# Graph network kernel: edge lists on two queues, bias added by PE, a shorter inverse root

**Trace summary.** The page is one execution under the profiler, slowest core; times in us unless marked ns, Lnnn a source line. Parts: engine busy times, 40 slices in busy tenths (PEclk is TensorE's granted clock), DMA queues, the critical chain, the costliest instruction groups (busy, mean ns, idle before and its releaser), DMA issues.

```text
span 2754.0 us, 45427 instructions
## 1 busy us (share of the span) xinstructions
PE 2166.8 (79%) x7689; PEld 1300.0 (47%) x7690; DVE 1636.5 (59%) x5784; ACT 371.2 (13%) x765; POOL 1515.0 (55%) x1591
## 2 busy tenths in 40 slices
PE   1667976777988888788888897988888868877665
PEld 0345444666544555433445564344455534444543
DVE  3988249788544567523455674345566624457677
ACT  0554320232000111100001110000011100000000
POOL 1000033000777777477777774777777567777772
PEclk9888985899778899956789997577899965667787
DMA  4000241000334444333344442334444343334341
GB/s 154 3 0 0 107 159 42 0 0 0 105 113 128 135 143 151 105 105 105 120 127 144 143 152 90 105 113 128 127 143 149 122 143 105 105 105 120 104 121 49
DMA packets 103156, 280.46 MB, mean 102 GB/s; under 512 B 27612, under 2 KB 38986, under 8 KB 102734
## 3 DMA queue, kind: packets, MB, share of 16 engines
q0 software_dynamic: 75264, 205.62, 25.5%
q10 hardware_dynamic: 17878, 62.19, 5.9%
q1 hardware_dynamic: 9848, 10.82, 1.3%
HBM read 219.61 MB, written 58.91 MB: 101 GB/s over the span
## 4 chain that ended last, share of the span: by engine, by line
PE 44%; DVE 15%; issue 13%; DMA 10%; POOL 10%; DVEq 4%; ACT 1%; POOLq 1%; SPq 1%; ACTq 0%
PE acc L464 25%; POOL ring L276 10%; DMA ring<-h_rows,idx 9%; PE hp L373 7%; PE pw L373 6%; DVE S L896 2%; PE acc L455 2%; DVE ring L746 1%; DVE hot_s L869 1%; DVE hot_n L869 1%; PE pw L349 1%; DVE S L919 1%; PE tr L362 1%; ACT XT L499 1%; POOLq L185 1%
## 5 line engine op out<-in xcount | busy, mean ns | idle before, releaser
L276 POOL DMA_INDIRECT ring<-h_rows,idx x1568 | 1507.3, 961 | 1189.2 <-issue 906.7
L464 PE MATMUL acc<-ring,S 128*128 x3712 | 1269.6, 477 | 250.9 <-SPq L229 137.3
L464 PEld LDWEIGHTS acc<-ring,S 128*128 128x128 f32 x3712 | 752.0, 225 | 744.8 <-issue 673.9
L919 DVE TENSOR_SCALAR S<-iota,ecol 128x128 f32<-128x128 f32 x1856 | 609.8, 370 | 791.0 <-PE acc L464 696.3
L373 PE MATMUL hp<-wts,XT 128*128 (+1 forms) x416 | 215.1, 665 | 22.4 <-ACT XT L499 22.4
L373 PE MATMUL pw<-wts,XT 128*128 (+1 forms) x384 | 204.6, 682 | 20.3 <-ACT XT L499 20.3
L869 DVE TENSOR_TENSOR hot_s<-iota,place 128x400 bf16<-128x400 f32 x196 | 112.4, 574 | 99.4 <-PE acc L416 84.7
L557 ACT ACTIVATE work<-work 128x256 f32<-128x256 f32 x100 | 41.7, 417 | 942.1 <-DVE work L949 931.6
L455 PE MATMUL acc<-wts,XT 128*128 (+1 forms) x400 | 122.5, 434 | 45.9 <-issue 39.2
L373 PEld LDWEIGHTS hp<-wts,XT 128*128 128x128 f32 x416 | 84.4, 214 | 122.3 <-issue 122.3
L373 PEld LDWEIGHTS pw<-wts,XT 128*128 128x128 f32 x384 | 80.1, 220 | 116.3 <-issue 116.3
(11 more groups left out here) (213 smaller groups left out, 1398.6 us busy)
## 6 DMA issues: line engine op xcount, KB each, us to landing
h_rows<-hst ACTq DMA_DIRECT2D x100, 512.0 KB
ring<-h_rows,idx POOLq DMA_INDIRECT x1568, 2.7
wts<-weights SPq DMA_DIRECT2D x32, 128.0 KB, 2.7
x_rows<-X ACTq DMA_DIRECT2D x1, 3200.0 KB, 10.1
wts<-x_rows ACTq DMA_DIRECT2D x1, 3200.0 KB, 12.6
X<-x SPq DMA_DIRECT2D x1, 3072.0 KB
out<-X ACTq DMA_DIRECT2D x2, 1024.0 KB
wts<-roots SPq DMA_DIRECT2D x8, 128.0 KB, 2.9
```

What stands on the lines that cost most here:

```text
L276: pool.indirect_dma_start(ring[:, k, :], None, h_gather, bass.IndirectOffsetOnAxis(ap=idx[:, g * J + j:g * J + j + 1], axis=0)).then_inc(l ...
L464: nc.tensor.matmul(accs[t % 2][:, 0:D], S[:, at * J + j, :], ring[:, bass.ds((c + j) % SLOTS, 1), :].rearrange("p a d -> p (a d)"), start= ...
L919: v.tensor_scalar(S[:, at * J + j, :], iota[:, t * P:(t + 1) * P], dst_c[:, bass.ds(c + j, 1)], inv_c[:, bass.ds(c + j, 1)], ALU.is_equal, ...
```

**Old kernel.**

| | us |
|---|---|
| median of 3 runs | 2757.57 (2754.5 to 2757.97) |
| profiled execution | 2755.74 |
| its span | 2754.0 |
| PE busy | 2166.8 (79%) |
| DVE busy | 1636.5 (59%) |
| POOL busy | 1515.0 (55%) |
| ACT busy | 371.2 (13%) |

**Task.**

```
W = zeros(256, 256); W[src, dst] = edge_weight        # of indices under 256
x = layernorm(x + x @ W)
X = x
for l in range(4):
    h   = einsum('ni,rio->rno', X, weights[l])        # 4 relations
    agg = segment_sum(h[etype, src] * inv_deg, dst)   # inv_deg of (dst, etype)
    out = agg + X @ roots[l] + biases[l]
    out = (out - mean(out)) * rsqrt(var(out) + 1e-5) * gamma[l] + beta[l]
    X   = elu(out) + X
out = layernorm(x + X)
```

**Modification.**

- **Lists.** Each list is loaded as 96 rows, one row and the rest of 336. dst and types are issued by SP, src, weights and then the two loads of nxt_i by ACT, ahead of its wait for the tables.
- **Bias.** PE adds ones (one row) times the bias row to the bank right after the root product. y is no longer made; bn_stats and z2 read the bank, and y_ready is raised by z2.
- **Inverse root.** The variance is halved with eps in one operation, the guess is taken from these bits in one more, with its sign negative, and a step is two operations: half*r*r, then (that - 1.5)*r. For one column that makes 8 in place of 12. The batched roots (all tiles, and the closing norms) go from 15 to 11.

```diff
-            for a, b in ((dst, nat_dst_i), (src, nat_src_i), (etype, nat_typ_i), (eweight, nat_w)):
-                sp.dma_start(b[0:NG - 1, :], a[0:full].rearrange("(g e) -> g e", e=GE)).then_inc(s["ld_nat_a"], 16)
-                sp.dma_start(b[NG - 1:NG, 0:rest], a[full:E].rearrange("(g e) -> g e", e=rest)).then_inc(s["ld_nat_b"], 16)
+        even = NG - 2
+            for a, b in pairs:
+                eng.dma_start(b[0:even, :], a[0:even * GE].rearrange("(g e) -> g e", e=GE)).then_inc(s["ld_nat_a"], 16)
+                eng.dma_start(b[even:NG - 1, :], a[even * GE:full].rearrange("(g e) -> g e", e=GE)).then_inc(s["ld_nat_b"], 16)
+                eng.dma_start(b[NG - 1:NG, 0:rest], a[full:E].rearrange("(g e) -> g e", e=rest)).then_inc(s["ld_nat_b"], 16)
+            edges_in(sp, ((dst, nat_dst_i), (etype, nat_typ_i)))
...
+            act.wait_ge(s["nat_zero"], 5)
+            edges_in(act, ((src, nat_src_i), (eweight, nat_w)))
+            act.dma_start(nxt_i[0:NG - 2, :], dst[GE:full].rearrange("(g e) -> g e", e=GE)[:, 0:1],
+                          allow_slow_non_contiguous=True).then_inc(s["ld_nxt"], 16)
+            act.dma_start(nxt_i[NG - 2:NG - 1, :], dst[full:full + 1].rearrange("(g e) -> g e", e=1)).then_inc(s["ld_nxt"], 16)
...
+                nc.tensor.matmul(accs[t % 2][:, 0:D], ones[0:1, :], bias_b[0:1, bass.ds(l, 1), :].rearrange("p a d -> p (a d)"),
+                                 start=False, stop=True, skip_group_check=True)
...
+            pe.wait_ge(s["ld_par"], 48)
...
+            GUESS = float(0x5F3759DF - 0x400000 - 2 ** 31)
+                v.tensor_scalar(vhalf[:], mv[:, 1:2], 0.5, 0.5 * EPS, ALU.mult, ALU.add).then_inc(sem, 1)
+                v.tensor_scalar(rs[0][:].bitcast(I32), vhalf[:].bitcast(I32), -0.5, GUESS, ALU.mult, ALU.add).then_inc(sem, 1)
+                    v.scalar_tensor_tensor(out=rsv[k][:], in0=rs[k][:], scalar=rs[k][:], in1=vhalf[:], op0=ALU.mult, op1=ALU.mult).then_inc(sem, 1)
+                    v.tensor_scalar(rs[k + 1][:], rsv[k][:], 1.5, rs[k][:], ALU.subtract, ALU.mult).then_inc(sem, 1)
...
-                v.tensor_tensor(y, accs[t % 2][:, 0:D], of(bias_b), ALU.add).then_inc(s["y_ready"], 1)
-                dve.wait_ge(s["y_ready"], e + 1)
-                statistics(el, "n_", y)
+                summed = accs[t % 2][:, 0:D]
+                statistics(el, "n_", summed)
+                root(el, "n_", lambda: v.scalar_tensor_tensor(out=z2, in0=summed, scalar=mv[:, 0:1], in1=of(gamma_b),
+                                                              op0=ALU.subtract, op1=ALU.mult).then_inc(s["y_ready"], 1))
+                dve.wait_ge(s["y_ready"], e + 1)
```

More of the change, by code:

```diff
@@ L143, in program @@
         mvx = sb("mvx", [P, NT, 2])
-        vex, rvx, rhx, *rsx = (work[:, 4, 32 * i:32 * i + NT] for i in range(7))
-        hbx = work[:, 5, 0:NT].bitcast(I32)
+        vhx, sqx, *rsx = (work[:, 4, 32 * i:32 * i + NT] for i in range(6))
         mvf = sb("mvf", [P, NT, 2])
-        fin = sb("fin", [P, 9, BATCH])
-        fin_bits = sb("fin_bits", [P, BATCH], I32)
+        fin = sb("fin", [P, 6, BATCH])
         mv = sb("mv", [P, 2])
-        veps = sb("veps", [P, 1])
-        half_bits = sb("half_bits", [P, 1], I32)
+        vhalf = sb("vhalf", [P, 1])
         rs = [sb(f"rs{k}", [P, 1]) for k in range(4)]
         rsv = [sb(f"rsv{k}", [P, 1]) for k in range(3)]
-        rsh = [sb(f"rsh{k}", [P, 1]) for k in range(3)]
         accs = [pb(f"acc{i}") for i in range(2)]
@@ L171, in program @@
                    S_ready agg_mm tiles_landed passed
-                   y_ready n_stats n_mv n_newton n_gamma n_beta n_min n_exp n_elu
+                   y_ready n_stats n_mv n_newton n_beta n_min n_exp n_elu
                    xn_ready xn_tr xnT_ready h_mm h_out h_stored0 h_stored1
@@ L196, in tile_visits, with edges_in @@
             return entry(eng, t + T_C, 0, NC - LEAST * J), entry(eng, t + T_E, LEAST * J, NC), entry(eng, t + T_W, 0, MAXV)
+        even = NG - 2
+        full, rest = (NG - 1) * GE, E - (NG - 1) * GE
+        def edges_in(eng, pairs):
+            for a, b in pairs:
+                eng.dma_start(b[0:even, :], a[0:even * GE].rearrange("(g e) -> g e", e=GE)).then_inc(s["ld_nat_a"], 16)
+                eng.dma_start(b[even:NG - 1, :], a[even * GE:full].rearrange("(g e) -> g e", e=GE)).then_inc(s["ld_nat_b"], 16)
+                eng.dma_start(b[NG - 1:NG, 0:rest], a[full:E].rearrange("(g e) -> g e", e=rest)).then_inc(s["ld_nat_b"], 16)
         @block.sync
@@ L805, in step_of_root @@
[L805 to L815, removed]
@@ L817, in root @@
-            def root(e, pre, between=None):
-                newton_root(e, s[pre + "newton"], mv[:, 1:2],
-                            (veps[:], half_bits[:], [a[:] for a in rs], [a[:] for a in rsv], [a[:] for a in rsh]), between)
+            GUESS = float(0x5F3759DF - 0x400000 - 2 ** 31)
+            def root(e, pre, between):
+                sem = s[pre + "newton"]
+                v.tensor_scalar(vhalf[:], mv[:, 1:2], 0.5, 0.5 * EPS, ALU.mult, ALU.add).then_inc(sem, 1)
+                dve.wait_ge(sem, e * 8 + 1)
+                v.tensor_scalar(rs[0][:].bitcast(I32), vhalf[:].bitcast(I32), -0.5, GUESS, ALU.mult, ALU.add).then_inc(sem, 1)
+                for k in range(3):
+                    dve.wait_ge(sem, e * 8 + (2 + 2 * k))
+                    v.scalar_tensor_tensor(out=rsv[k][:], in0=rs[k][:], scalar=rs[k][:], in1=vhalf[:], op0=ALU.mult, op1=ALU.mult).then_inc(sem, 1)
+                    if k == 0:
+                        between()
+                    dve.wait_ge(sem, e * 8 + (3 + 2 * k))
+                    v.tensor_scalar(rs[k + 1][:], rsv[k][:], 1.5, rs[k][:], ALU.subtract, ALU.mult).then_inc(sem, 1)
+                dve.wait_ge(sem, e * 8 + 8)
@@ new lines, in batch_root @@
+            def batch_root(sem, at, var, half, est, sq):
+                v.tensor_scalar(half, var, 0.5, 0.5 * EPS, ALU.mult, ALU.add).then_inc(sem, 1)
+                dve.wait_ge(sem, at + 1)
+                v.tensor_scalar(est[0].bitcast(I32), half.bitcast(I32), -0.5, GUESS, ALU.mult, ALU.add).then_inc(sem, 1)
+                for k in range(3):
+                    dve.wait_ge(sem, at + (2 + 3 * k))
+                    v.tensor_tensor(sq, est[k], est[k], ALU.mult).then_inc(sem, 1)
+                    dve.wait_ge(sem, at + (3 + 3 * k))
+                    v.tensor_tensor(sq, sq, half, ALU.mult).then_inc(sem, 1)
+                    dve.wait_ge(sem, at + (4 + 3 * k))
+                    v.scalar_tensor_tensor(out=est[k + 1], in0=sq, scalar=1.5, in1=est[k], op0=ALU.subtract, op1=ALU.mult).then_inc(sem, 1)
+                dve.wait_ge(sem, at + 11)
@@ L848, in _ @@
             dve.wait_ge(s["x_mv"], NT)
[L849 to L863 removed]
+            batch_root(s["x_newton"], 0, mvx[:, :, 1], vhx, rsx, sqx)
             for t in range(NT):
@@ L986, in final_norms @@
                 n = hi - lo
[L987 to L989 removed]
+                half, sq, est = fin[:, 0, 0:n], fin[:, 1, 0:n], [fin[:, 2 + k, 0:n] for k in range(4)]
                 dve.wait_ge(s["f_mv"], hi)
[L991 to L1004 removed]
+                batch_root(s["f_newton"], b * 11, mvf[:, lo:hi, 1], half, est, sq)
                 for t in range(lo, hi):
```

53 lines of the change are left out of this document (1 added, 52 removed).

**Predicted.** POOL's gathers, one every 1.25 us, were taken to set the pace inside layers, so gains come only outside. Terms -28.8 - 0.2 + 0.4 - 1.2 - 9.1 = -38.9 took 2755.74 to 2716.8, told as 2717; range 2708 to 2729.

**After the run.** New time over old: 0.984, so faster.

The changed kernel takes 2711.3 us (median; 2709.65 to 2715.53) against 2756.3 of the kernel before in the same rounds: a ratio of 0.984, 95% interval 0.982 to 0.986. The forecast was 2717, range 2708 to 2729.

A forecast was written before the change was run, and what follows sets the result against it.

The forecast's parts named there:

- Lists: Start of the kernel: lists split into 96 rows spread over engines, first cast at 9.3 us, 28.8 us earlier.
- B: Rival at the start: the x transfer crowds the lists, first cast at 14.5 us, total 2722; chance 0.08.
- D: Rival at the start: 96-row transfers stay on one engine, none of the 28.8 us gained, total 2745.5; chance 0.02.
- Root over all tiles: Ahead of layer 0: the batched root loses one step, -0.2 us.
- Bias bare before layer 0: Before the first visit of layer 0: the bias product stands uncovered once, +0.4 us (0 to 0.9).
- Bias on PE: Each tile on PE: one more product of 256 columns, 0.48 us, hidden by PE's idle time.
- Pauses: Between layers: first norm lets visits start 0.85 us sooner, bias takes 0.48 back; three pauses together -1.2 us.
- rival E: Rival inside layers: PE becomes the bound, bias adds up to 0.48 us per tile, total 2765; chance 0.04.
- the last norm's own shortening is lost to ACT: Pause between layers: the last tile's norm waits for ACT's evictions, so its own 0.85 us gains nothing.
- Tail: End of the last layer: ten norms 0.85 us shorter each, three closing roots 0.2 each, together -9.1 us.
- Rival A: Last layer: gathers take over, only some 3 of the tail's 9.1 us come, total 2723; chance 0.10.
- rival C: Last layer's end: shorter idle keeps PE's clock up, 6 us more gained, total 2711; chance 0.07.

The follow-up runs named there:

- e2: Kernel before with each list split into 96 rows, one row and a rest, all list and nxt_i transfers on SP: 2727.3 us, ratio 0.990.
- e3: Kernel before with two lists on SP and two on ACT, each still as 97 rows and a rest: 2756.5 us, ratio 1.000.
- e4: Changed kernel with four small filler instructions on VectorE ahead of the look-up loop: 2725.5 us, ratio 0.9884.
- e12: Kernel before with 60 small filler instructions on VectorE ahead of the look-up loop: 2747.3 us, ratio 0.997.
- e5: Changed kernel with the bias added by VectorE again, no bias product on PE: 2716.6 us, ratio 0.9842, on a chip where the kernel before takes 2759.9.
- e6: Changed kernel with the bias product issued twice: 2726.4 us, ratio 0.988, on a chip where the kernel before takes 2759.9.
- e9: Changed kernel, unaltered, timed again: 2713.2 us, ratio 0.9849 to the kernel before.
- e1: Kernel before with only the edge-list change (96-row split, both queues): 2726.5 us, ratio 0.9890.
- e7: Changed kernel with the next tile's bias product ahead of the previous tile's node products, layers 0 to 2: 2711.2 us, ratio 0.9826.

**Why the prediction was right and wrong.**

- **Lists: right.** 29.2 us against 28.8, first cast at 8.9 to 9.4 in all kernels with the split. The prediction's step, that the split and not the second queue does it, was confirmed by e2 and e3. Rivals B and D fell. Of B there may be a trace: the last list takes 3.8 us from issue to cast in the changed kernel, where x is under way from 5.14 us on, and 2.4 in e2, where x follows at 7.75; that x is the reason isn't shown.
- **Root over all tiles: nothing to see.** The stretch from first cast to first node product takes 248.2 to 252.5 us over all profiles, whatever the root, so neither 0.2 nor the +1.9 of the table has a meaning.
- **Look-up loop: missed, 11.2 us.** No step of the prediction dealt with code that the diff leaves alone. The root over all tiles lost four instructions ahead of this loop, and this place of the code is what e4 and e12 show to be worth 0.21 us in each of 48 rounds of two groups, some 10 of the 11 us. It is no property of the shorter root: four fillers take it away. As far as the forecast goes, this gain was luck.
- **Bias bare before layer 0: mis-sized.** +1.2 in place of +0.4: the product stands at the low clock there (root product 2.07 us and bias product 1.22, where they take 1.03 and 0.69 at the end of a layer), and e5, without it, has the 4.1 us of the kernel before.
- **Bias on PE: mis-sized.** 0.71 us a tile in place of 0.48, and 0.82 in PE's loop from turn to turn; a second one right behind costs 0.43 (e6).
- **Pauses: wrong.** The failing step is "the first norm lets these start 0.85 sooner, the bias takes 0.48 back". Its first half held in size: PE did wait for VectorE's S in a layer's last tiles, and with the shorter norm but no product on PE (e5) the last norm begins 13.3 us after the last gather in place of 14.1 (six profiles with the old norm). Its second half took one tile and too small a price. The product adds 0.82 us to a loop that takes 10.50 bare and that took 11.16 with its waits, so PE's own loop of 11.32 becomes the bound, 0.17 slower than before in the mean of the last turns, and the delay adds up: the last norm begins at 15.3 (two profiles). So the product took back 2.0 us and not 0.48. With it ahead of the node products the last norm begins at 13.2 to 13.5. This is rival E, which I gave 0.04, at the one place where PE has less idle time than the product takes, and worth 3.6 us in three pauses instead of 48. That the last norm's own shortening is lost to ACT was right: its exponential comes 0.40 us behind hst, as in the earlier trace rows, and 5.46 us after the norm's first instruction, before and after.
- **The rest of a pause is mostly the clock's.** After the exponential the pauses differ in the last node products, 3.67 us in some and 5.1 to 6.6 in others, of the same kernel too (granted clock 1.00 over the short ones, 0.55 to 0.72 over the long), and in the 5.7 to 7.2 us from their end to the next gather. In the changed kernel's layer 1 the granted clock is 1.00 for the products at 1635.1 and 0.60 for the first of those at 1641.8, after PE waited 2.05 us for VectorE and 0.56 for ACT: part of these ran at the lower of the two levels, 1.2 GHz. The same waits stand ahead of products of 3.67 us in layer 1 of the kernel before, so what decides it no row shows. Three pauses together scatter by 8 us, from 92.7 to 100.7 with the old norm; the +3.1 of the table alone would prove nothing, the start of the last norm does.
- **Tail: right.** 9.5 us in these two profiles; 47.7 (mean of six with the old norm) to 39.4 (mean of two) is 8.3. The chain of a tile became 0.84 us shorter there, as forecast: bias sum 0.46, shift 0.19, fillers 3 x 0.064. That z3 waits 0.09 longer after the last step (3.04 from statistics to z3) is so in layers 0 to 2 alone. That the statistics and z2 read the bank costs nothing, as assumed (0.43 and 0.48 us as in the earlier trace rows). Ten times 0.84 and three closing roots are 9.0. The 0.7 between that and 8.3 is within the scatter (46.2 to 49.9 with the old norm); that a second bias product makes the tail longer (e6) hints that the first isn't free there either. Rival A (gathers take over) fell, as PE waits for S alone. So did rival C (clock): a visit takes 469 ns here, 443 in e9, and 468 and 454 with the old norm (the kernel before, e1), so nothing in it belongs to the change.
- **Sum.** Against the forecast of -38.9: look-up -11.2, pauses +4.3, cast to products +2.1, bias bare +0.8, gathers -1.2, lists and tail -0.8, node products to gather +0.1, together -5.9: the -44.8 measured. That the total lies so near is in part luck: without the look-up loop's gain the profiled execution would have taken 2722 us, in the range still, but 5 above the forecast.

**What to carry to other kernels.**

Lists of 97 rows went at the rate of one engine (25 to 26 GB/s) on one queue or two, and lists of 96 did not, so look at a transfer's row count before adding queues. A product that is "free" beside a mean idle of 3 us a tile isn't in the few tiles ahead of a pause where less is idle than it takes (0.66 us a turn against 0.82 here): put it into a wait that is there in every tile (e7). And when a total fits a forecast, split it by milestones all the same: here two errors of 11 and 4 us, with opposite signs, stood behind a good one.

**What the runs showed of the hardware.**

The time of a short loop on VectorE depended on where its instructions lie: 3.61 or 3.82 us for two groups of the same work, some 10 us over 48 rounds; 4 added instructions took the shorter time away, 12 left the longer one, and 60 brought the shorter to the kernel before. The lost time is put down to no other engine and lies mostly around the loop's branch (174 and 289 ns ahead of it and behind it in the kernel before, 77 and 176 in the changed one). A bias product with one row of weights (1x128 by 1x256) costs PE 0.71 us, a second one right behind 0.43, where a visit with 128 rows takes 0.45 (5.45 for 12): fewer rows made it no cheaper.
